# The last feed-forward unrolled, with a group's first products ahead of the second ones of the group before, and group 0 begun inside the attention

## The edit

The loop of the last feed-forward becomes straight code on all engines. `g_h` is doubled and moved, the second products alternate between banks 3 and 1, the transposes go to bank 4 (group 0) or 2, and the first products to banks 5, 6, 7 and 4. TensorE's order becomes: first products of group i + 1, then the bias and second products of group i, with the transposes of group i + 2 in their middle. Group 0's transposes are issued at step `NP` of the attention's drain and its first products at step `NP + 1`, ahead of the attention's final projection; the norm of group 1 and the ReLUs of group 0 are placed in the drain too. The norm of group i + 2 now follows the update of group i - 1.

```diff
@@ -2270,6 +2270,9 @@
                     l3a_queries_act(act, i + 1)
                 if at == 7 and i + 2 < NG:
                     l3a_keys_act(act, i + 2)
+            if L3F < layers:
+                l3f_turned_act(act, 0)
+                l3f_relu_act(act, 0)
 
         def l3a_values_dve(dve, i):
             dve.wait_ge(l3a_v_psum, i + 1)
@@ -2322,8 +2325,14 @@
                     norm_apply_dve(dve, *ahead)
                 if n < NP:
                     turned_p(2 * n + 1)
+                if n == NP and L3F < layers:
+                    norm_stats_dve(dve, ended, L3F, 1)
+                if n == NP + 1 and L3F < layers:
+                    l3f_apply_dve(dve, 1)
                 if n % HP == 2 and half >= 0:
                     outputs(half)
+                    if n > NP and L3F < layers:
+                        l3f_relu_dve(dve, 0)
                 if n + 2 < NP:
                     maxima(2 * n + 4)
                     maxima(2 * n + 5)
@@ -2434,6 +2443,10 @@
                         summed((n - 3) // 2)
                 if n >= HP and n % HP == 0 and n < NP + 3:
                     summed((n - 4) // 2)
+                if n == NP and L3F < layers:
+                    l3f_turn_pe(pe, 0)
+                if n == NP + 1 and L3F < layers:
+                    l3f_first_pe(pe, 0)
                 if at == 1 and i + 1 < NG:
                     if i:
                         pe.wait_ge(l3a_half, i)
@@ -2452,8 +2465,9 @@
                     pe.wait_ge(l3a_v, i + 2)
                     l3a_keys_pe(pe, i + 2)
 
-        areas[0] = 0
-        g_h = work(C3, T)
+        areas[0] = EVEN
+        g_h = [work(C3, T) for _ in range(2)]
+        assert areas[0] <= EVEN + 2 * C2 * T
         l3f_sum, l3f_w, l3f_psum, l3f_by_act, l3f_by_dve = (
             sem(f"l3f_{n}") for n in "sum w psum by_act by_dve".split())
 
@@ -2487,50 +2501,98 @@
                 norm_pool(pool, L2A, i)
                 l2a_padded_pool(pool, i)
 
+        def l3f_turn_bank(i):
+
+            return 2 if i else 4
+
+        def l3f_y_bank(i):
+
+            return (3, 1)[i % 2]
+
+        def l3f_bank(c):
+
+            return (5, 6, 7, 4)[c]
+
+        def l3f_turned_act(act, i):
+            act.wait_ge(xnT_psum, turned(L3F) + i + 1)
+            act.activation(xnT[:, :, :], by4(l3f_turn_bank(i)), ACT.Copy).then_inc(xnT_ready, 1)
+
+        def l3f_relu_act(act, i):
+            if i >= 2:
+                act.wait_ge(y_ready, 4 * L3F + i - 1)
+            for c in (0, 2):
+                act.wait_ge(l3f_psum, i * C3 + c + 1)
+                act.activation(g_h[i % 2][:, c, :], bank[l3f_bank(c)][:, :], ACT.Relu, bias=W("l3_b1", c, 1)).then_inc(l3f_by_act, 1)
+
         def l3f_act(act, ended):
-            with act.Fori(0, NG) as i:
-                turned_act(act, L3F, i)
-                for c in (0, 2):
-                    act.wait_ge(l3f_psum, i * C3 + c + 1)
-                    act.activation(g_h[:, c, :], bank[1 + c][:, :], ACT.Relu, bias=W("l3_b1", c, 1)).then_inc(l3f_by_act, 1)
+            for i in range(1, NG):
+                l3f_turned_act(act, i)
+                l3f_relu_act(act, i)
+
+        def l3f_relu_dve(dve, i):
+            if i >= 2:
+                dve.wait_ge(y_ready, 4 * L3F + i - 1)
+            for c in (1, 3):
+                dve.wait_ge(l3f_psum, i * C3 + c + 1)
+                dve.tensor_scalar(g_h[i % 2][:, c, :], bank[l3f_bank(c)][:, :], W("l3_b1", c, 1), 0.0, ALU.add, ALU.max)\
+                   .then_inc(l3f_by_dve, 1)
+
+        def l3f_apply_dve(dve, i):
+
+            dve.wait_ge(xnT_psum, turned(L3F) + i)
+            norm_apply_dve(dve, L3F, i)
 
         def l3f_dve(dve, ended):
-            def body(i, stats, apply):
-                for c in (1, 3):
-                    dve.wait_ge(l3f_psum, i * C3 + c + 1)
-                    dve.tensor_scalar(g_h[:, c, :], bank[1 + c][:, :], W("l3_b1", c, 1), 0.0, ALU.add, ALU.max)\
-                       .then_inc(l3f_by_dve, 1)
-                stats()
-                apply()
-                update_dve(dve, L3F, i, 5)
-            over_groups_dve(dve, ended, L3F, 3, body)
+            for i in range(NG):
+                if i + 2 < NG:
+                    norm_stats_dve(dve, ended, L3F, i + 2)
+                    l3f_apply_dve(dve, i + 2)
+                if i + 1 < NG:
+                    l3f_relu_dve(dve, i + 1)
+                update_dve(dve, L3F, i, l3f_y_bank(i))
+            ended.straight_over()
+
+        def l3f_turn_pe(pe, i):
+            pe.wait_ge(xn_ready, normed(L3F) + i + 1)
+            if i == 0:
+                pe.wait_ge(l3a_exp, 2 * NP)
+            for b in range(GB):
+                last = pe.transpose(by4(l3f_turn_bank(i))[:, b, :], xn[:, b, :], W("ident"))
+            last.then_inc(xnT_psum, 1)
+
+        def l3f_first_pe(pe, i):
+            if i == 0:
+                pe.wait_ge(l3f_w, 2)
+            pe.wait_ge(xnT_ready, turned(L3F) + i + 1)
+            for c in range(C3):
+                if i:
+                    pe.wait_ge((l3f_by_act, l3f_by_dve)[c % 2], 2 * i - 1 + c // 2)
+                pe.matmul(bank[l3f_bank(c)][:, :], W("l3_W1T", c * 128, 128), xnT[:, :, :], start=True, stop=True)\
+                  .then_inc(l3f_psum, 1)
 
         def l3f_pe(pe):
-            pe.wait_ge(l3f_w, 2)
-            pe.wait_ge(l3f_bias, 1)
-            begun(pe, L3F, 0)
-            turn_pe(pe, L3F, 0)
-
-            def turn(i, last_turn):
-                pe.wait_ge(xnT_ready, turned(L3F) + i + 1)
-                for c in range(C3):
-                    pe.matmul(bank[1 + c][:, :], W("l3_W1T", c * 128, 128), xnT[:, :, :], start=True, stop=True)\
-                      .then_inc(l3f_psum, 1)
-                begun(pe, L3F, i)
-                bias_pe(pe, 5, g_b2[:, :])
-                pe.wait_ge(l3f_by_act, i * 2 + 2)
-                pe.wait_ge(l3f_by_dve, i * 2 + 2)
+            def second(i):
+                if i >= 2:
+                    begun(pe, L3F, i - 1)
+                bias_pe(pe, l3f_y_bank(i), g_b2[:, :])
+                pe.wait_ge(l3f_by_act, 2 * i + 2)
+                pe.wait_ge(l3f_by_dve, 2 * i + 2)
+                y = by4(l3f_y_bank(i))
                 for b in range(GB):
-                    if b == GB - 1 and not last_turn:
-                        turn_pe(pe, L3F, i + 1)
+                    if b == GB // 2 and i + 2 < NG:
+                        l3f_turn_pe(pe, i + 2)
                     for c in range(C3):
-                        last = pe.matmul(by4(5)[:, b, :], g_h[:, c, b * S:(b + 1) * S], W("l3_W2T", c * 128, 128),
+                        last = pe.matmul(y[:, b, :], g_h[i % 2][:, c, b * S:(b + 1) * S], W("l3_W2T", c * 128, 128),
                                          start=False, stop=(b == GB - 1 and c == C3 - 1))
                 last.then_inc(y_ready, 1)
 
-            with pe.Fori(0, NG - 1) as i:
-                turn(i, False)
-            turn(NG - 1, True)
+            pe.wait_ge(l3f_bias, 1)
+            l3a_copied(pe, 2 * NP - 1)
+            l3f_turn_pe(pe, 1)
+            for i in range(NG):
+                if i + 1 < NG:
+                    l3f_first_pe(pe, i + 1)
+                second(i)
 
 
         programs = {
```

## The program it belongs to

```python
def _L3_ffn_ref(x, W1, b1, W2, b2):
    ...
    Wq1 = _quantize(W1)
    Wq2 = _quantize(W2)
    h = jax.nn.relu(jnp.einsum('bsd,fd->bsf', x, Wq1) + b1)
    out = jnp.einsum('bsf,df->bsd', h, Wq2) + b2
    return out
...
x = x + jnp.tanh(g_xattn[3]) * _L3_xattn_ref(_layernorm(x, axis=-1), ctx_1024, ctx_1024, ...)
x = x + jnp.tanh(g_ffn[3]) * _L3_ffn_ref(_layernorm(x, axis=-1), L3_ffn_W1, L3_ffn_b1, L3_ffn_W2, L3_ffn_b2)
```

## The kernel as it stood

| What | Before |
|---|---|
| Median of 3 runs | 741.37 us (740.45 to 751.07) |
| The profiled execution's time | 740.07 us |
| Its span in the trace | 738.3 us |
| TensorE busy in the span | 610.0 us (83%) |
| VectorE busy | 511.2 us (69%) |
| ScalarE busy | 365.0 us (49%) |
| GpSimd busy | 179.1 us (24%) |
| Mean granted TensorE clock | 0.896 of full speed |

### Profiler output for the unedited kernel

How to read it: one execution, slowest core, us unless ns; L and a number is a source line. 1 busy time by engine, 2 the same in 40 slices (tenths; PEclk the granted TensorE clock), 3 DMA queues, 4 the chain that set the end, 5 groups by cost and what they waited for, 6 DMA issues and landing times.

```text
span 738.3 us, 11504 instructions
## 1 busy us (share of the span) xinstructions
PE 610.0 (83%) x4230; PEld 403.6 (55%) x4230; DVE 511.2 (69%) x1163; ACT 365.0 (49%) x855; POOL 179.1 (24%) x189
## 2 busy tenths in 40 slices
PE   4664850489998999989987879999889999999786
PEld 2553420186665666656655445656575666666465
DVE  4687799869996776655766866766645686776353
ACT  4421588381014555555333265555556777767111
POOL 3115200069961017021110022222250021000010
PEclk9965785689998999988675699999999999999899
DMA  8600000000000000000000000000000000000000
GB/s 313 265 0 0 0 1 0 0 1 1 0 1 1 1 0 1 1 1 0 2 1 0 0 1 1 1 2 1 1 2 0 2 2 2 1 2 2 1 29 29
DMA packets 3510, 12.41 MB, mean 17 GB/s; under 512 B 512, under 2 KB 640, under 8 KB 3328
## 3 DMA queue, kind: packets, MB, share of 16 engines
q1 hardware_dynamic: 3456, 11.69, 4.1%
HBM read 10.64 MB, written 1.05 MB: 16 GB/s over the span
## 4 chain that ended last, share of the span: by engine, by line
PE 51%; DVE 25%; issue 16%; ACT 5%; POOL 1%; DMA 1%; SPq 1%; DVEq 0%; POOLq 0%
PE bank L1318 3%; PE bank L2006 3%; PE bank L783 3%; PE bank L1303 3%; PE bank L2054 2%; PE bank L2363 2%; PE bank L2008 2%; PE bank L2098 2%; PE bank L980 2%; PE bank L2087 2%; PE bank L1708 2%; PE bank L2372 2%; PE bank L2069 2%; PE bank L802 2%; PE bank L1699 2%
## 5 line engine op out<-in xcount | busy, mean ns | idle before, releaser
L296 POOL TENSOR_TENSOR rstd<-var,minus_half 128x4 f32<-128x4 f32 x28 | 29.4, 1048 | 257.3 <-DVE var L249 257.3
L2249 ACT ACTIVATE area<-bank,area 128x128 f32<-128x128 f32 x256 | 72.9, 397 | 19.4 <-DVE area L2284 19.4
L1992 POOL TENSOR_TENSOR area<-area 128x512 f32<-128x512 f32 x32 | 32.6, 1040 | 80.7 <-DVE area L1915 80.7
L2284 DVE TENSOR_REDUCE area<-bank 128x4 f32<-128x512 f32 x64 | 41.1, 684 | 12.1 <-PE bank L2363 12.0
L1834 ACT ACTIVATE area<-bank,area 128x128 f32<-128x128 f32 x128 | 36.1, 375 | 24.8 <-DVE area L1924 24.8
L883 POOL TENSOR_TENSOR area<-ctx,k_rot 128x512 f32<-128x512 f32 x32 | 40.9, 1313 | 0.0
L2006 PE MATMUL bank<-xnT,pack 128*128 128x512 f32 x64 | 36.4, 670 | 4.8 <-DVE area L1890 2.6
L796 PE MATMUL bank<-onesb,identb 128*128 128x512 bf16 x30 | 8.9, 468 | 34.3 <-ACT area L643 34.3
L980 PEld LDWEIGHTS bank<-area,pack 128*128 128x128 f32 x256 | 30.5, 192 | 10.9 <-DVE area L935 7.6
L2372 PE MATMUL bank<-pack,area 128*128 128x128 f32 x256 | 35.2, 278 | 1.5 <-ACT area L2249 1.1
L2363 PE MATMUL bank<-area 32*128 32x512 f32 x128 | 36.1, 640 | 0.0
(11 more groups left out here) (352 smaller groups left out, 1513.3 us busy)
## 6 DMA issues: line engine op xcount, KB each, us to landing
pack<-in_pack SPq DMA_DIRECT2D x1, 4309.5 KB, 20.4
out<-x_all SPq DMA_DIRECT2D x4, 256.0 KB, 2.2
pack<-in_pack SPq DMA_DIRECT2D x1, 576.0 KB, 10.7
x_all<-in_x SPq DMA_DIRECT2D x2, 256.0 KB, 4.1
area<-in_cell SPq DMA_DIRECT2D x2, 256.0 KB, 5.0
area<-in_seq SPq DMA_DIRECT2D x2, 256.0 KB, 5.7
ctxT<-in_ctxT SPq DMA_DIRECT2D x2, 256.0 KB, 5.6
ctx<-in_ctx SPq DMA_DIRECT2D x2, 256.0 KB, 6.2
```

What stands on the lines that cost most here:

```text
L1992: pool.tensor_tensor(t_p[:, m % 6, :, :], t_p[:, m % 6, :, :], bc(t_g[:, u % 2, half * C2:(half + 1) * C2], C2, -S), ALU.mult).then_inc(l2 ...
L2249: last = act.activation(c_p[:, m % 4, g, :], by4(4 + m % 4)[:, g, :], ACT.Exp, bias=c_nmax[:, m % 4, g:g + 1])
L2284: dve.tensor_reduce(c_nmax[:, m % 4, :], by4(4 + m % 4), AX_X, ALU.max, negate=True).then_inc(l3a_max, 1)
```

## Timing with the edit

Change in run time: -1.6%.

| | Before | After |
|---|---|---|
| Median of 5 executions | 741.37 us (738.99 to 751.07) | 728.33 us (725.87 to 735.48) |
| Ratio | | 0.9844 (95% interval 0.9802 to 0.9887) |
| Profiled execution's time | 740.07 us | 735.48 us |
| Its span | 738.3 us | 733.7 us |
| Mean granted clock | 0.896 | 0.895 |

The changed kernel is 11.6 us faster by the ratio (1.56%, so within 2%); the difference of the medians is 13.0 us. All of the diff lies between these two points.

What follows compares the result with a forecast made beforehand. TensorE was taken as fed by a chain, not full: group 1's first products at 695.0, plus 27.4 and 0.75, end x at 723.2 against 735.75, 12.6 us less; forecast 728.7 us, range 726 to 732.5.

Steps and rivals of the forecast that it cites:

- The head: Attention's tail: group 0's transposes and first products go into the wait for VectorE; group 1's first products start at 695.0 us.
- the sum: Start of group 1's first products: 688.97 plus about 0.5, 3.6, 0.6 and 1.2 gives 695.0 us.
- a term of 0.5: Attention's tail: group 0's transposes, about 0.5 us, counted towards the start of group 1's first products.
- The clock: Group 0's first products: the filled gap should keep the upper clock; otherwise about 3.1 us come back.
- The order: Each feed-forward group: idles of 0.72 us before second products and 0.83 us before the next transposes go.
- The term: Group 1's first products to x's last update: blocks of 28.4 us, 27.4 back to back, plus the update of 0.75.

## Review

### Why the prediction was right

The prediction was 728.7 us, from 12.6 us less in the last feed-forward and the attention's tail. Measured were 728.33 us against 741.37, inside the range of 726 to 732.5, and in the traces 13.28 us less between two points of the work that both kernels share: from the start of the attention's last projection but one to the end of the last update of `x` (51.13 to 37.85 us, called the stretch here).

**The main cause** is that TensorE, whose chain sets the end, no longer stands idle or at half clock in this stretch. Its idle time there fell from 9.3 us (2.50, 0.78 and 0.69 before group 0's first products, then four waits of 0.72 and three of 0.82) to one wait of 0.69, which is 8.6 us; the upper clock under group 0's first products is 3.07 us (6.77 to 3.70). The 1.6 us left of the 13.28 are, by difference, the blocks' closing up: a block of second products is 3.73 us long in its row, but the next one's bias product starts 3.57 us after it, and a block in front of a wait shows that end in full. Two parts of the change bring it, and each was run alone. With group 0 begun in the attention's tail and the old order after it, the stretch took 42.49 us, 8.64 less than before; with the new order alone it took 45.13 us, 6.00 less. Opening the loop alone left it at 51.08 us.

**The head.** The prediction said that group 0's transposes and first products fit into the time in which VectorE makes the attention's last reciprocal, and that group 1's first products would then start at 695.0 us, 10.38 us behind the attention's last projection but one. In the trace it is 10.39 us. (The terms that it added up give 694.87, not 695.0, so the sum was off by 0.14 us and not by 0.01.) It had group 0's first products push the final projection by about a microsecond, and they did by 0.96 us; the transposes between the last sums pushed it by another 0.73 us, which the sum held as a term of 0.5. Together the projection started 1.69 us later (8.54 us behind the same point, 6.85 before).

**The clock.** The prediction said that the filled gap keeps the upper clock, worth 3.1 us. This held: in all four traces in which the gap between the attention's last sums and its final projection was filled, group 0's first products took 3.70 us at a granted clock of 1.00; in all four in which it was not, the clock was at 0.50 when they began, and they took 5.15 to 6.77 us. With ten products that nothing reads put into the gap of the kernel before, the time from the last sums to the end fell by 3.07 us, though no useful work had moved. So about 3 us of the head's 8.6 are clock, and 1.5 where the clock came back sooner. The ten products are one trace, in which the clock had also dipped and come back just before the gap; that all four filled gaps kept the clock and all four unfilled ones lost it is the stronger evidence. The Trainium skill, "TensorE: Matmul & The Clock Gate", section "HAM oscillation — how this bites in real kernels", says that idle gaps of TensorE bring the lower clock back. These eight traces agree in that: 3.70 us at 1.00 with the gap filled, 5.15 to 6.77 us begun at 0.50 with it open.

**The order.** The prediction said that the waits of 0.72 and 0.83 us in each group go. They did: TensorE's waits for ReLUs (2.9 us) and norms (2.5 us) vanished from the trace, and a group takes 7.7 us instead of 9.72; the waits are 1.55 of these 2.0 us, the rest is the closing up named above. From group 1's first products to the last update the prediction had 28.15 us (27.4 and the update of 0.75); measured were 27.46. The term was 0.7 us too large, because a block's row holds the drain of its last product, which the next block hides: in the kernel after, the chain of work that ended last has a group's first products at 3.44 us (priced at 3.66, their row before), second blocks at 3.57 to 3.59 (priced at 3.81) and transposes at 0.44 (priced at 0.66). The prediction took 1 us off for this; 1.7 were due.

**What was not foreseen** is how little one median says here. Executions of the kernel before ranged from 734.56 to 752.42 us. A second set, twelve executions of the changed kernel, had a median of 734.58 us, which is outside the predicted range, against 740.04 for the kernel before, a ratio of 0.9896 (0.9843 to 0.9948), where the first set had 0.9844 (0.9802 to 0.9887). The mean of all 17 executions of the changed kernel is 732.4 us, that of 71 of the kernel before 742.6: 10.3 us less, with a standard error of about 1.2 (an estimate from their spread). The traces give 11.6 to 13.3 us for the stretch, by whether the clock came back early in the kernel before. That the first median met the forecast to 0.4 us is therefore partly luck; the 10.39 and 37.85 us in the trace are what bears it out. Most of the spread between the traces lies ahead of the change: in one window, between the same two evictions some 340 and 230 us before the end of the attention, eight traces took 109.6 to 119.2 us at a mean granted clock of 0.83 to 0.77, and from there to the changed stretch all took 220.1 to 220.2. The same page of the Trainium skill, section "What's actually happening", says that the place at which the clock changes varies from run to run of the same kernel; the 5.15 and 6.77 us of the same block in two executions of the kernel before agree.

**What stays open.** Both traces of the changed kernel spent 119.2 us in that earlier window, the six others 109.6 to 115.4. The diff does not touch its instructions. The longer window is no fixed price of the changed program: its first trace is of the slowest of five executions (735.48 us), and the other four took 725.87 to 729.10, 6.4 to 9.6 us less, while the stretch took 37.85 us in both traces. Whether the changed program meets the longer window more often, which would take part of the gain back, or two traces of eight did by chance, was not settled. Nor was why the kernel with only its loop opened had five long executions (over 749 us) of ten, where the kernel before had ten over 747 of 31; the ratio of 1.008 rests on these, and its stretch was unchanged.

### What to carry to other kernels

Where a dependent chain leaves the matrix engine idle at the seam of two stages, look for products of the next stage whose inputs are ready: here they hid most of their own length (0.96 us of 3.54 showed) and kept the clock up besides. Together that was worth more (8.6 us, of which 3.1 are clock) than reordering the steady part (6.0 us). Price a pipelined block by the distance from one block's start to the next, not by its busy row, which holds a drain that a neighbour hides. Where executions spread by more than the gain, time the changed stretch in the trace between two points that both kernels share, and use whole times to see whether something was lost elsewhere, which even 17 executions of the changed kernel left open here.

### What the runs showed of the hardware

- The granted clock fell to 0.50 although TensorE never stood still for more than 2.50 us: before, between 688.97 and 694.28 us it ran two short blocks with idles of 2.50, 0.78 and 0.69 us, and the mean clock was 0.92 from 692 to 694 us and 0.50 from 694 to 696 us, so it was down when the next block began.
- With a filler of ten 128x512 products in bf16 (2.33 us) in that gap, the next block of first products ran at 1.00 (one trace).
- The same block of eight instructions took 6.77, 6.75, 6.69 and 5.15 us in four executions in which the clock was at 0.50 at its start, and 3.70 us in four in which it was at 1.00.
- Opening a loop of four turns on three engines left the distance of its turns at 9.72 us.
